# Head attention of token tiles 1 to 3: the low parts of the keys contracted over 128 rows

### What does this kernel compute?

```python
scores = jnp.einsum('nhbqd,nhbkd->nhbqk', qb, kb) / math.sqrt(d)
scores = jnp.where(valid[None, None, :, None, :], scores, NEG)
probs = jax.nn.softmax(scores, axis=-1)
ctx = jnp.einsum('nhbqk,nhbkd->nhbqd', probs, vb)
...
g_scores = jnp.einsum('nhqd,nhkd->nhqk', qg, k) / math.sqrt(d)   # the global queries see all keys
```

### Which lines change?

For tiles 1 to 3 the matmul with the keys' low part takes all 128 rows: `qstack` against a copy of `klo` that stands in both halves (`klo` for even heads, a new `klo_odd` for odd heads). It also adds the product low times low. VectorE makes the second copies, three tensor copies of 64x512 per pair of heads, in units 4, 6, ... 18. The masking matmuls move behind it. Tile 0 keeps the 64-row matmul and its order. The wait for the mask flag moves ahead of the first matmul. The new tile takes the place of `raw`; so gamma, beta and the buffers of the layer norm move to the place of `xT`, and the loads of gamma and beta wait until the projection of the keys is done.

```diff
+        late = pin("late", [P, 4, 2048], X_AT)
+        klo_odd = pin("klo_odd", [P, NC, T], S_AT, F32R)
...
-        gam = raw[:, 0, 0:D]
...
+        gam = late[:, 0, 0:D]
...
-            sp.wait_ge(piece_lo, SK + 4)
+            sp.wait_ge(proj_ready, A_SK + NC)
             sp.dma_start(gam, gamma.partition_broadcast(P)).then_inc(affine_full, 16)
...
+            def stack_lo(j):
+
+                dve.wait_ge(piece_lo, SK + 4)
+                dve.wait_ge(proj_out, A_SK + j + 1)
+                odd = klo[HD:P, j, :].bitcast(F32)
+                V.tensor_copy(klo_odd[HD:P, j, :], odd).then_inc(odd_kept, 1)
+                V.tensor_copy(klo_odd[0:HD, j, :], odd).then_inc(odd_kept, 1)
+                dve.wait_ge(hs_ready, 2 * j + 2)
+                dve.wait_ge(odd_kept, 2 * j + 2)
+                V.tensor_copy(klo[HD:P, j, :], klo[0:HD, j, :].bitcast(F32)).then_inc(lo_stacked, 1)
...
+                if u in (4, 6, 8, 10, 12, 14, 16, 18):
+                    stack_lo(u // 2 - 2)
...
-                dst = psum[:, u % 3, :]
-                nc.tensor.matmul(dst, qstack[:, h, at], kstack[:, h, :], start=True, stop=False)
                 pe.wait_ge(flag_ready, u + 1)
                 if u == 0:
                     pe.wait_ge(far_ready, 1)
-
-                for lo, hi in ((0, i * P - P // 2), ((i + 1) * P + P // 2, T)):
-                    if hi > lo:
-                        nc.tensor.matmul(dst[:, lo:hi], flag[:, u % FLAGS, :], far[:, lo:hi], start=False, stop=False)
-                nc.tensor.matmul(dst, qstack[half, h, at], klo[half, h // 2, :], start=False,
-                                 stop=True).then_inc(hs_ready, 1)
+                dst = psum[:, u % 3, :]
+                nc.tensor.matmul(dst, qstack[:, h, at], kstack[:, h, :], start=True, stop=False,
+                                 skip_group_check=True)
+                if i >= 1:
+                    if i == 1 and h % 2 == 0:
+                        pe.wait_ge(lo_stacked, h // 2 + 1)
+                    nc.tensor.matmul(dst, qstack[:, h, at], (klo_odd if h % 2 else klo)[:, h // 2, :], start=False,
+                                     stop=False, skip_group_check=True)
+                spans = [(lo, hi) for lo, hi in ((0, i * P - P // 2), ((i + 1) * P + P // 2, T)) if hi > lo]
+                for n, (lo, hi) in enumerate(spans):
+                    last = i >= 1 and n == len(spans) - 1
+                    ins = nc.tensor.matmul(dst[:, lo:hi], flag[:, u % FLAGS, :], far[:, lo:hi], start=False, stop=last,
+                                           skip_group_check=True)
+                if i == 0:
+                    ins = nc.tensor.matmul(dst, qstack[half, h, at], klo[half, h // 2, :], start=False, stop=True,
+                                           skip_group_check=True)
+                ins.then_inc(hs_ready, 1)
```

More of the change, by code:

```diff
@@ L186, in program @@
         onehot = slot[:, 1, 1, 0:NT * TILES].rearrange("p (i t) -> p i t", i=NT)
-        gam = raw[:, 0, 0:D]
-        bet = raw[:, 0, D:2 * D]
-        xln = raw[:, 1, 0:D]
-        xff = raw[:, 1, D:2 * D]
+        gam = late[:, 0, 0:D]
+        bet = late[:, 0, D:2 * D]
+        xln = late[:, 1, 0:D]
+        xff = late[:, 1, D:2 * D]
         over = xln[:, 0:HALF]
@@ L195, in program @@
         nval = NT * SLICE
-        wide = [vflat[:, D:2 * D], raw[:, 0, 0:D], raw[:, 0, D:2 * D], raw[:, 1, 0:D]]
+        wide = [vflat[:, D:2 * D], late[:, 2, 0:D], late[:, 2, D:2 * D], late[:, 3, 0:D]]
         ubuf = vflat[:, 0:3 * nval].rearrange("p (n i j) -> p n i j", n=3, i=NT)
@@ L233, in program @@
         f_ready, fh_ready, k_stacked = sem("f_ready"), sem("fh_ready"), sem("k_stacked")
+        odd_kept, lo_stacked = sem("odd_kept"), sem("lo_stacked")
         sq_ready, norm_part = sem("sq_ready"), sem("norm_part")
@@ L305, in k_rows @@
         def k_rows(j):
-            return qf[:, j % 2, :] if j < NC - 1 else raw[:, 1, D:D + T]
+            return qf[:, j % 2, :] if j < NC - 1 else late[:, 3, 0:T]
         def consumed(eng, m):
```

### What did one profiled run look like?

The page is one execution under the profiler, slowest core; times in us unless marked ns, Lnnn a source line. Parts: engine busy times, 40 slices in busy tenths (PEclk is TensorE's granted clock), DMA queues, the critical chain, the costliest instruction groups (busy, mean ns, idle before and its releaser), DMA issues.

```text
span 1272.5 us, 14666 instructions
## 1 busy us (share of the span) xinstructions
PE 1217.4 (96%) x5874; PEld 1002.5 (79%) x5874; DVE 772.8 (61%) x1044; ACT 493.7 (39%) x718; POOL 98.0 (8%) x149
## 2 busy tenths in 40 slices
PE   5999999999999999999999999999999999999961
PEld 4888888878888888888888888887888887788750
DVE  5332358875756747657567476534464358568887
ACT  4321234453442443435425434331242145655531
POOL 3000000000000000000000000000010114143322
PEclk8999999999999999999999999999999999999985
DMA  5222032142041231421422313232322010000001
GB/s 203 89 95 81 1 123 85 57 165 100 34 166 66 99 129 38 164 90 45 156 76 90 121 55 114 90 160 99 116 92 108 34 66 33 1 1 1 1 1 66
DMA packets 16580, 105.41 MB, mean 83 GB/s; under 512 B 2176, under 2 KB 2304, under 8 KB 4736
## 3 DMA queue, kind: packets, MB, share of 16 engines
q1 hardware_dynamic: 16512, 104.48, 22.7%
HBM read 102.38 MB, written 2.10 MB: 82 GB/s over the span
## 4 chain that ended last, share of the span: by engine, by line
PE 91%; DVE 5%; ACT 1%; POOL 1%; issue 1%; DMA 0%; DVEq 0%; POOLq 0%
PE psum L1610 52%; PE psum L1754 23%; PE psum L1991 4%; PE psum L1975 3%; PE psum L1707 2%; PE psum L1956 2%; PE psum L1948 1%; PE psum L1955 1%; PE psum L1620 1%; PE psum L1911 0%; PE psum L1645 0%; POOL slot L494 0%; DVE xres L1603 0%; ACT slot L562 0%; DVE xs L1488 0%
## 5 line engine op out<-in xcount | busy, mean ns | idle before, releaser
L1610 PE MATMUL psum<-slot,xT 128*128 128x512 f32 x1776 | 450.4, 391 | 0.9 <-issue 0.9
L1610 PEld LDWEIGHTS psum<-slot,xT 128*128 128x128 f32 x1776 | 332.5, 188 | 69.4 <-issue 1.3
L1610 PE MATMUL psum<-xT,slot 128*128 128x512 f32 x744 | 172.3, 391 | 0.6 <-POOL slot L494 0.6
L1754 PE MATMUL psum<-slot,qT 128*128 128x512 f32 x680 | 163.7, 392 | 2.3 <-DVE slot L1058 1.3
L1610 PEld LDWEIGHTS psum<-xT,slot 128*128 128x128 f32 x744 | 138.9, 188 | 30.0 <-POOL slot L494 1.0
L1754 PEld LDWEIGHTS psum<-slot,qT 128*128 128x128 f32 x680 | 126.5, 188 | 28.9 <-issue 3.3
L1754 PE MATMUL psum<-slot,qs 128*128 128x512 f32 x504 | 118.4, 389 | 0.0
L649 ACT CAST slot<-slot_raw 128x2048 fp32r<-128x2048 f32 x39 | 74.9, 1920 | 100.5 <-PE psum L1610 55.9
L1754 PEld LDWEIGHTS psum<-slot,qs 128*128 128x128 f32 x504 | 94.5, 188 | 19.6
L1610 PE MATMUL psum<-xslot,xT 128*128 128x512 f32 x240 | 93.5, 389 | 0.0
L1058 DVE TENSOR_TENSOR slot<-slot_raw,slot 128x2048 fp32r<-128x2048 f32 x39 | 89.0, 2287 | 4.8 <-ACT slot L649 3.6
(11 more groups left out here) (228 smaller groups left out, 1460.6 us busy)
## 6 DMA issues: line engine op xcount, KB each, us to landing
slot_raw<-in_keys_dram SPq DMA_DIRECT2D x25, 1024.0 KB, 4.8
slot_raw<-in_values_dram SPq DMA_DIRECT2D x17, 1024.0 KB, 4.8
xslot_raw<-in_values_dram SPq DMA_DIRECT2D x15, 1024.0 KB, 4.8
xslot_raw<-in_keys_dram SPq DMA_DIRECT2D x7, 1024.0 KB, 4.9
xres<-in_x_dram SPq DMA_DIRECT2D x8, 512.0 KB, 4.4
raw<-in_wq_dram SPq DMA_DIRECT2D x4, 1024.0 KB, 6.4
raw<-in_wk_dram SPq DMA_DIRECT2D x4, 1024.0 KB, 4.9
raw<-in_wv_dram SPq DMA_DIRECT2D x4, 1024.0 KB, 4.8
```

The source lines that it names most:

```text
L1610: ins = nc.tensor.matmul(dst, st(a), mov(c), start=first and n == 0, stop=last and n == 2, skip_group_check=shared)
L1754: ins = nc.tensor.matmul(psum[:, bank0 + m, :], q_part(f, a, c, m), half_rows(k_buf(g, (K_LO if b else K_HI)[f]), c), start=first and b == ...
```

### How fast was the old version?

| | before |
|---|---|
| median of 3 runs | 1274.2 us (1273.82 to 1275.33) |
| profiled execution, and its span | 1274.3 us, 1272.5 us |
| TensorE busy over the span | 1217.4 us (96%) |
| VectorE busy | 772.8 us (61%) |
| busy tenths of slices 35 to 40 of 40 (1081.6 us to the end), TensorE | 9 9 9 9 6 1 |
| the same, VectorE | 5 6 8 8 8 7 |
| granted TensorE clock in 1080 to 1220 us | 1.00 |

### Did it help?

Change in run time: -1.0%.

| | before | after |
|---|---|---|
| median | 1274.11 us (1273.82 to 1275.33, 4 runs) | 1261.37 us (1258.94 to 1261.61, 4 runs) |
| ratio | | 0.9897, 95% interval 0.9884 to 0.9910 |
| profiled execution, and its span | 1274.3 us, 1272.5 us | 1261.58 us, 1259.8 us |
| VectorE busy over the span | 772.8 us | 786.0 us |

A forecast was written before the change was run, and what follows sets the result against it. TensorE was taken to set the pace in the head attention, VectorE close behind. Saving 0.30 us over 48 units gives 14.4 us, less 2.4 us for VectorE: 12 us off 1274.2, so 1262.2 us, range 1257 to 1268.

The forecast's parts named there:

- 0.21 us behind the 64-row matmul: Head attention, TensorE: 0.43 us from the 64-row matmul's start to the transposes, against 0.22 us among 128-row matmuls; 0.21 us saved.
- about 0.1 us in front of it: Masking matmuls ahead of the 64-row matmul take 0.23 us, not 0.11; about 0.1 us put to the late 64-row load.
- 0.30 us a unit, 14.4 us in all: Head attention: both savings around the 64-row matmul together, 0.30 us a unit, 14.4 us over 48 units.
- the moved masking matmuls may give a little back: TensorE, masking matmuls in their new place: a little lost where a 64-column one hides no load; no size given.
- 2.4 us lost in tiles 2 and 3: Saving uses up nearly all of VectorE's 0.35 us idle time a unit, and routing steps come in bursts; 2.4 us taken off.
- the added copies cost nothing: 24 added VectorE copies fall where it is about half busy, first used about ten units later; cost nothing.
- the tail moves up whole: The tail, starting with the last unit's maximum, moves earlier by the whole gain.
- The way to the other side: Load late from element type change, not 64 rows; bursts plus copies stop TensorE; about 1277 us; slower by over 0.2%: 0.02.

### Why was the prediction right, and where the missing gain went?

**The main cause.** The kernel became 12.7 us faster because the change removed two changes between 128 and 64 rows from each of 48 units, which had cost about 0.3 us a unit. A matmul's weight load runs under the matmul ahead of it when both use 128 rows; at a change to 64 rows and at the change back it starts late, so that its time is no longer hidden. With the new order kept and only the rows put back to 64, the kernel took 1278.2 us against 1261.4 us; with the rows kept at 128 and only the old order put back, it took 1261.65 us. Counted over tiles 1 to 3, 13.2 us went, and the order has 0.5 us of that. The Trainium skill, TensorEngine Tiling (Array Packing), under Key Properties, says that changing the tiling mode, and not only the tile, drains TensorE. The traces here agree, with 0.24 us of idle time before the late loads. The Trainium skill, TensorE: Matmul & The Clock Gate, under The mechanism, says that a load is pulled ahead of matmuls in flight when its row group does not conflict or when it goes to the background weight buffer, and further down that it overlaps them only when the row group differs. The first leaves room for the 128-row loads seen here. The second is not what these traces show: 128-row loads behind 128-row matmuls had no idle time in front of them, and the loads at a change of rows did.

**Step: 0.21 us behind the 64-row matmul.** Right. From its start to the next work on TensorE it was 0.43 us, and is 0.23 us: 0.20 us saved.

**Step: about 0.1 us in front of it.** Right. The masking matmuls of tile 2 took 0.23 us up to the next matmul and take 0.14 us.

**Step: 0.30 us a unit, 14.4 us in all.** A little low, by 0.9 us. An undisturbed unit fell by 0.34 us in tile 1, 0.29 in tile 2 and 0.34 in tile 3, 15.3 us over the three tiles. The two stretches around the low parts' matmul gave 0.28 to 0.29 us in every tile. The rest came from a term that the prediction does not have: in tiles 1 and 3 the four transposes took 0.49 us and take 0.43 and 0.44 us, and their loads, which began together with them, now begin 0.07 and 0.15 us ahead of them. In tile 2, the tile of the one unit that was read for the prediction, they stayed at 0.49 us.

**Step: the moved masking matmuls may give a little back.** Wrong in sign. With 128 rows the new order is 0.03 us a unit better in tiles 1 and 2 than the old one, and the same in tile 3; over the three tiles it is worth 0.5 us.

**Step: 2.4 us lost in tiles 2 and 3, because VectorE has only 0.35 us a unit to spare.** The size was near: 2.1 us over the three tiles, 0.3 of them in tile 1, where nothing had been taken off. The reason held for 0.8 us. Two long distances, at units 38 and 54, are VectorE's: with two of its routing steps left out they went from 2.56 and 2.76 us to 2.28 and 2.22 us, and the three tiles were 0.8 us shorter.

The other 1.3 us stood in the last two or three units of each tile, where GpSimd works on a product and a sum of 2.36 us each for the layer norm. Those take as long as before, while the units beside them became shorter, so the steps that meet GpSimd did so sooner. VectorE's residual sum, which had started at their end or just behind it and taken 0.68 to 0.84 us, now fell beside the second of them and ran 2.1 to 2.4 us. The mask flag that GpSimd makes next then ran beside that sum and took 0.68 us, and TensorE waited for it with the first matmul of the unit. With the sum moved one unit later the flag took 0.36 us and that unit came on time. But nothing was gained, as ScalarE's sign step, which waited 0.7 to 0.8 us for GpSimd, held the copy for the next transposes. With both moved the three tiles were 0.7 us shorter than in the kernel after. What the prediction overlooked are these two holders, on engines that it never looked at. The change itself moved the wait for the flag ahead of the unit's first matmul. No run puts that wait back alone, so it is not shown whether the flag would have held TensorE in the old place.

**Step: the added copies cost nothing.** Right. They took 0.42 us each on VectorE, 3 in every other unit from unit 4 to 18, and tile 0 lasted 30.17 us in both kernels, from unit 3 to unit 16.

**Step: the tail moves up whole.** Right: 51.4 us from the last maximum before, 51.5 us after.

**The way to the other side**, that the late load came from the change of element type, is refuted. The change of type ahead of the transposes is still there, and their load is on time. With the 64 rows put back in the new order, the load behind them was late by 0.24 us although it served a masking matmul of the same type.

**The total.** Forecast were 12.0 us, and the medians differ by 12.7. Over tiles 1 to 3 the gain was 13.2 us, as 0.9 us more were saved and 0.3 us less were lost than forecast. In the profiled executions the head attention began 0.57 us later after the change, where the start differed by over 2 us between the traces of this case. That the total came nearer to the forecast than the gain in the three tiles is luck.

### What carries over to other kernels?

A matmul over 64 rows between matmuls over 128 rows costs more than its columns: here 0.3 us a unit, more than its 0.22 us of streaming. If the missing half can be filled by a copy made once, at idle time of another engine, the full-height matmul is the cheaper one; if not, put the short ones next to each other: two of 256 columns, one behind the other, took no longer than one of 512. When such a change shortens a pipelined unit, look in the queue of every engine that feeds it for long steps whose length does not change, here 2.36 us on GpSimd, and count on giving some gain back there.

### What did the runs show of the hardware beyond that?

A VectorE sum of two SBUF tensors, 128x512, took 2.10 us when it was issued at 1137.43 us, while a GpSimd sum of two SBUF tensors ran from 1136.63 for 2.36 us, and 0.68 us when it was issued behind it. The slow one ended 0.54 us after GpSimd did, so it stood nearly still beside it. The Trainium skill, SBUF — State Buffer, under Who interferes with whom, says that a VectorE instruction with two SBUF inputs contends with a GpSimd instruction that reads SBUF. The rows agree. GpSimd's mask flag right behind took 0.68 us with the rest of VectorE's sum beside it, and 0.36 us without.

The granted clock was not the same in the first 30 us of two traces whose code is the same there. Columns: stretch, length, then busy us and count of PE, PEld, DVE, ACT, POOL, then clock, DMA share and GB/s. The kernel before:

```profile
10.00:20.00 10.00, 6.59 (x32) 5.18 (x30) 7.80 (x13) 7.51 (x11) 7.85 (x15) 0.87 0.36 124
20.00:30.00 10.00, 9.79 (x35) 7.93 (x36) 3.70 (x4) 3.03 (x4) 0.00 (x0) 0.79 0.54 203
```

The kernel after without the two routing steps:

```profile
10.00:20.00 10.00, 7.39 (x32) 5.97 (x32) 7.79 (x13) 7.54 (x12) 8.01 (x16) 1.00 0.39 128
20.00:30.00 10.00, 9.87 (x43) 8.18 (x44) 3.85 (x4) 2.96 (x4) 0.00 (x0) 1.00 0.56 206
```

With the clock lower in 20 to 30 us (0.79, a mix of the two levels 1.2 and 2.4 GHz, where the other had 1.00, the full 2.4 GHz), TensorE got through 35 matmuls in place of 43, and the first matmul of unit 3 stood at 1081.02 us against 1079.25 us. In both traces TensorE had been nearly idle ahead of these stretches (under 0.4 us busy in the first 10 us). The clock record alone does not tell it, though: in the trace of the kernel after, 20 to 30 us show 1.00 as well, with 33 matmuls, and unit 3 stood at 1081.59 us. Why executions differ there stays open. It is also why a difference under 1 us had to be read from the distances between units.
